# Eviction with bias and GELU in one ScalarE instruction, and an output tail by quarters

**Trace summary.** The page is one execution under the profiler, slowest core; times in us unless marked ns, Lnnn a source line. Parts: engine busy times, 40 slices in busy tenths (PEclk is TensorE's granted clock), DMA queues, the critical chain, the costliest instruction groups (busy, mean ns, idle before and its releaser), DMA issues.

```text
span 7017.0 us, 59897 instructions; the slowest of 8 cores (6972.6 to 7017.0 us)
## 1 busy us (share of the span) xinstructions
PE 5267.7 (75%) x21139; PEld 2146.4 (31%) x21139; DVE 2641.5 (38%) x4063; ACT 1528.1 (22%) x1263; POOL 311.7 (4%) x598
## 2 busy tenths in 40 slices
PE   5177777777877777777777777777777777788878
PEld 1033332333333333333333233333333333333333
DVE  4633334333333333333333333334333333322224
ACT  0022222222122212221222222222222222200100
POOL 0000000000000000000000000000000000000000
PEclk8588888888988888888888888888888888899986
DMA  2055554555554545554554545554554555566631
GB/s 56 1 81 92 98 97 83 96 96 96 93 96 90 96 87 98 94 96 84 98 97 90 94 84 96 96 95 85 97 96 87 97 99 95 96 118 119 125 68 48
DMA packets 91268, 633.59 MB, mean 90 GB/s; under 512 B 10944, under 2 KB 11584, under 8 KB 16736
## 3 DMA queue, kind: packets, MB, share of 16 engines
q0 software_dynamic: 84816, 612.42, 47.9%
q1 hardware_dynamic: 6160, 17.34, 0.7%
HBM read 1233.52 MB, written 8.39 MB: 177 GB/s over the span
## 4 chain that ended last, share of the span: by engine, by line
PE 37%; DVE 27%; ACT 16%; DMA 13%; issue 6%; DVEq 1%; ACTq 0%; POOLq 0%; SPq 0%
PE psarena L687 23%; DVE hbuf L641 9%; DMA wring<-wproj_s 8%; ACT ebuf L573 7%; ACT hbuf L649 6%; PE psarena L633 6%; DVE mxT L566 6%; DVE ebuf L579 4%; DMA wring<-wfc_s 2%; PE psarena L515 2%; DVE acc L711 2%; DVE t_v L708 2%; DMA wring<-wprojs_s 1%; ACT L573 1%; ACT L649 1%
## 5 line engine op out<-in xcount | busy, mean ns | idle before, releaser
L687 PE MATMUL psarena<-hbuf,wring 128*128 128x512 bf16 x9216 | 2253.5, 407 | 775.8 <-ACT ebuf L573 434.2
L633 PE MATMUL psarena<-xn,wring 128*128 128x512 bf16 x9216 | 2187.0, 399 | 254.8 <-DVE hbuf L641 207.4
L687 PEld LDWEIGHTS psarena<-hbuf,wring 128*128 128x128 bf16 x9216 | 937.2, 103 | 2119.0 <-issue 1208.4
L633 PEld LDWEIGHTS psarena<-xn,wring 128*128 128x128 bf16 x9216 | 917.2, 102 | 1544.2 <-issue 610.3
L573 ACT ACTIVATE ebuf<-psarena,negT 128x2048 f32<-128x2048 f32 x256 | 503.7, 1967 | 3940.1 <-DVE negT L568 3939.3
L641 DVE TENSOR_SCALAR hbuf<-psarena,bfc_sb 128x512 bf16<-128x512 f32 x1152 | 865.0, 751 | 306.3 <-PE psarena L633 199.6
L708 DVE TENSOR_TENSOR t_v<-g_sb,psarena 128x512 f32<-128x512 f32 x256 | 176.0, 687 | 2061.4 <-PE psarena L687 2040.4
L566 DVE TENSOR_REDUCE mxT<-psarena 128x1 f32<-128x2048 f32 x256 | 586.7, 2292 | 30.1 <-PE psarena L554 5.7
L649 ACT ACTIVATE hbuf<-hbuf 128x8192 bf16<-128x8192 bf16 x72 | 506.1, 7030 | 402.3 <-DVE hbuf L641 401.6
L554 PE MATMUL psarena<-kg,qg 64*128 64x512 bf16 x1024 | 290.2, 407 | 259.5 <-ACT ebuf L573 259.3
L577 DVE RECIPROCAL recT<-sT 128x1 f32<-128x1 f32 x256 | 41.9, 164 | 1059.5 <-ACT ebuf L573 1059.5
(11 more groups left out here) (89 smaller groups left out, 1223.0 us busy)
## 6 DMA issues: line engine op xcount, KB each, us to landing
wring<-wfc_s POOLq DMA_DIRECT2D x256, 1024.0 KB, 8.3
wring<-wproj_s POOLq DMA_DIRECT2D x256, 1024.0 KB, 8.2
wring<-wfcs_s POOLq DMA_DIRECT2D x32, 1024.0 KB, 8.7
wring<-wprojs_s POOLq DMA_DIRECT2D x32, 1024.0 KB, 9.0
xstage<-x_in SPq DMA_DIRECT2D x16, 512.0 KB, 3.6
out<-ostage SPq DMA_DIRECT2D x16, 512.0 KB, 2.7
ipring<-win_s POOLq DMA_DIRECT2D x8, 512.0 KB, 9.5
wring<-win_s POOLq DMA_DIRECT2D x2, 1024.0 KB, 7.5
```

Source lines behind the costliest of these rows:

```text
L633: tn.matmul(bank(b), mring.tile(cc, ti), xn[:, k * L + t * 512: k * L + t * 512 + 512], start=(k == 0), stop=(k == NC - 1)),
L687: tn.matmul(bank(b), mring.tile(cck, ti), hbuf[:, k * 512:(k + 1) * 512], start=(k == 0 and not seeded), stop=(k == NHC - 1)),
```

**Old kernel.**

| | before |
|---|---|
| time, median of 4 executions | 7015.52 us (7003.29 to 7091.49) |
| profiled execution: its time / span of its slowest core | 7018.54 / 7017.0 us |
| TensorE busy with matmuls | 5267.7 us, 75% |
| VectorE busy | 2641.5 us, 38% |
| ScalarE busy | 1528.1 us, 22% |
| TensorE idle before second-layer matmuls (L687) | 775.8 us, 434.2 of it ended by the exponential L573 |
| TensorE idle before score matmuls (L554) | 259.5 us, 259.3 of it ended by the exponential L573 |
| TensorE idle before first-layer matmuls (L633) | 254.8 us, 207.4 of it ended by the eviction L641 |
| granted TensorE clock, mean of a core | 0.862 to 0.869 |

**Task.**

```python
xn = _layernorm(x, axis=-1)                      # x: (8, 2048, 1024) f32
x = x + attn(xn) + ffn(xn)

# attn: 16 heads of 64
att = einsum('blhd,bmhd->blmh', q, k) * scale
att = softmax(att, axis=2)
opt = einsum('blmh,blhd->blhd', att, v)          # row sums of att times v
return opt @ w_out.T + b_out

# ffn: one shared expert and eight routed ones, hidden size 4096, top 2 by gate
shared = gelu(xf @ Wfc_s + bfc_s) @ Wproj_s + bproj_s
for e in range(8):
    routed += (gelu(xf @ Wfc[e] + bfc[e]) @ Wproj[e] + bproj[e]) * gate[:, e:e+1]
```

**Patch.** In the first FFN layer, one ScalarE activation per bank reads PSUM, adds the bias, applies GELU and writes `hbuf`; VectorE's eviction and the two long GELUs of a unit go. The second layer waits once, for all GELUs of the unit. In the tail the output projection goes token quarter by token quarter, its two weight chunks are streamed once for each quarter, and the transposes and stores of a quarter follow right behind it. Buffers of the attention stage are closed earlier, and the tail waits for the work that used them.

```diff
-    for i in range(2):
-        mseq.append(wout_s[:, i * CHUNK_COLS:(i + 1) * CHUNK_COLS])
+    for tt in range(NTT):
+        for i in range(2):
+            mseq.append(wout_s[:, i * CHUNK_COLS:(i + 1) * CHUNK_COLS])
...
-                    msev = pl.emit("vector", lambda v, b=b, hm=hm, e=e:
-                                   v.tensor_scalar_add(
-                                       hbuf[:, hm * 512:(hm + 1) * 512], bank(b),
-                                       bfc_sb[:, e * 32 + hm: e * 32 + hm + 1]),
-                                   [("pT", last)], inc="pV")
-                    bk.release([b], "pV", msev)
-                if g2 == NHC // 4 - 1 or g2 == NHC // 2 - 1:
-                    half = 0 if g2 == NHC // 4 - 1 else 1
-                    ms_gelu_half[half] = pl.emit(
-                        "scalar", lambda s, half=half: s.activation(
-                            hbuf[:, half * 8192: (half + 1) * 8192],
-                            hbuf[:, half * 8192: (half + 1) * 8192],
-                            AF.Gelu_apprx_tanh),
-                        [("pV", msev)], inc="pS")
+                    msgl = pl.emit("scalar", lambda s, b=b, hm=hm, e=e: s.activation(
+                        hbuf[:, hm * 512:(hm + 1) * 512], bank(b),
+                        AF.Gelu_apprx_tanh,
+                        bias=bfc_sb[:, e * 32 + hm: e * 32 + hm + 1]),
+                        [("pT", last)], inc="pS")
+                    bk.release([b], "pS", msgl)
...
+            ms_gelu_all = pl.cnt["pS"]
...
-                            w = [wready, ("pS", ms_gelu_half[0])] + bk.acquire(b)
+                            w = [wready, ("pS", ms_gelu_all)] + bk.acquire(b)
...
-                            if k == NHC // 2 and i == 0:
-                                w.append(("pS", ms_gelu_half[1]))
...
     stageC.close()
+    stageB.close()
...
-    for m in range(NC):
-        c = op_chunk0 + m // 4
...
-        bs = 0 if m % 2 == 0 else 4
...
+    for tt in range(NTT):
+        for m in range(NC):
+            c = op_chunk0 + tt * 2 + m // 4
+            wready = mring.use(c)
+            b = m
...
+        for tc in range(tt * 4, tt * 4 + 4):
+            slot = ostage[tc % 2]
...
+                msT = pl.emit("tensor", lambda t, cch=cch, tc=tc, b=b: t.transpose(
+                    bank(b, P), acc[:, cch * L + tc * P: cch * L + (tc + 1) * P],
+                    ident[:, :]), w, inc="pT")
...
-    for tc in range(NTC):
-        slot = ostage[tc % 2]
...
```

More of the change, by code:

```diff
@@ L616, in _build_nc @@
                 bk.release([bG], "pV", msgc)
-            ms_gelu_half = [None, None]
             for g2 in range(NHC // 2):
@@ L727, in _build_nc @@
     rh = dsb("rh", [NH, L], F32)
+    ostage = [dsb(f"ostage{i}", [P, D], F32) for i in range(2)]
+    ms_tail_bar = (("pS", pl.cnt["pS"]), ("pV", pl.cnt["pV"]),
+                   ("pT", pl.cnt["pT"]))
     ms_selT = dma("sync", lambda sy: sy.dma_start(
@@ L737, in _build_nc @@
         w0 = [wready, ("pV", ms_xn_all), ("dB", ms_bias)] \
-            + bk.acquire(bs, bs + 1, bs + 2, bs + 3)
+            + bk.acquire(bs, bs + 1, bs + 2, bs + 3) + list(ms_tail_bar)
         lasts = [None] * NTT
@@ L756, in _build_nc @@
                                    bank(bs + tt), b_in_sb[:, 16 + j:17 + j]),
-                               [("pT", lasts[tt])], inc="pV")
+                               [("pT", lasts[tt])] + list(ms_tail_bar),
+                               inc="pV")
             bk.release([bs + tt], "pV", ms_v_all)
@@ L801, in _build_nc @@
             "dG", [("pV", ms_vs_all)])
-    for m in range(NC):
-        c = op_chunk0 + m // 4
-        wready = mring.use(c)
-        bs = 0 if m % 2 == 0 else 4
[L807 to L810, removed]
+    ms_store = {}
+    for tt in range(NTT):
[3 more added lines that the diff above has]
+            b = m
+            w0 = [wready, ("pV", ms_vs_all)] + bk.acquire(b)
+            last = None
+            for k in range(NC):
                 ti = (m % 4) * 8 + k
-                lasts[tt] = pl.emit("tensor", lambda t, c=c, ti=ti, k=k, tt=tt,
-                                    bs=bs: t.matmul(
-                                        bank(bs + tt), mring.tile(c, ti),
+                last = pl.emit("tensor", lambda t, c=c, ti=ti, k=k, tt=tt, b=b:
+                               t.matmul(bank(b), mring.tile(c, ti),
                                         vbuf[:, k * L + tt * 512:
@@ L817, in _build_nc @@
                                         start=(k == 0), stop=(k == NC - 1)),
[L818 to L821, removed]
+                               w0 if k == 0 else (),
+                               inc=("pT" if k == NC - 1 else None))
+            msad = pl.emit("vector", lambda v, m=m, tt=tt, b=b:
                            v.scalar_tensor_tensor(
                                acc[:, m * L + tt * 512: m * L + tt * 512 + 512],
-                               bank(bs + tt), b_out_sb[:, m:m + 1],
+                               bank(b), b_out_sb[:, m:m + 1],
                                acc[:, m * L + tt * 512: m * L + tt * 512 + 512],
                                ALU.add, ALU.add),
[L827 to L831, removed]
+                           [("pT", last)], inc="pV")
+            bk.release([b], "pV", msad)
+            if m == 3 or m == 7:
+                mring.done(c)
+        for tc in range(tt * 4, tt * 4 + 4):
+            slot = ostage[tc % 2]
+            msc = None
+            for cch in range(NC):
+                b = cch % 2
+                w = [("pV", msad)] + bk.acquire(b)
+                msT = pl.emit("tensor", lambda t, cch=cch, tc=tc, b=b: t.transpose(
+                    bank(b, P), acc[:, cch * L + tc * P: cch * L + (tc + 1) * P],
+                    ident[:, :]), w, inc="pT")
+                wv = [("pT", msT)]
+                if tc >= 2:
+                    wv.append((f"dO{tc % 2}", ms_store[tc - 2]))
+                msc = pl.emit("vector", lambda v, s=slot, cch=cch, b=b:
+                              v.tensor_copy(s[:, cch * P:(cch + 1) * P],
+                                            bank(b, P)), wv, inc="pV")
+                bk.release([b], "pV", msc)
+            ms_store[tc] = dma("sync", lambda sy, s=slot, tc=tc: sy.dma_start(
+                out=out_d[tc * P:(tc + 1) * P, :], in_=s[:, :]),
+                f"dO{tc % 2}", [("pV", msc)])
     assert mring.issued == len(mseq), (mring.issued, len(mseq))
```

**Estimate beforehand.** The prediction took VectorE's queued evictions and the long GELUs, not matmuls, to bound the first FFN layer. 7015 - 620 + 15 = 6410 us, put at 6430 for units starting with a projection burst; 8 in 10 between 6290 and 6660.

**Effect.** Run time went down by 6.9%.

The changed kernel takes 0.9312 of the time before (95% interval 0.9293 to 0.9331): 6.9% faster. Its profiled execution took 6517.59 us, 501 us less than the 7018.54 us of the profiled one before.

What follows compares the result with a forecast made beforehand.

Steps and rivals of the forecast that it cites:

- What bounded the unit: First FFN layer: not matmul (7.0 us per chunk) but VectorE's queued evictions and two 7 us GELUs; 86.64 us per unit.
- The new loop: First FFN layer per chunk: ScalarE 8.75 us, about 9.6 with read-outs and hand-offs; TensorE about 9, nearly level.
- The gain of 620 us: First FFN layer: seven steps between a unit's exponentials take 67.2 us instead of 86.64, over 32 units.
- 19.4 us for each of 32 units: First FFN layer: saving per unit, seven steps falling from 86.64 to 67.2 us; 256 exponentials, eight to a unit.
- The allowance of 20 us: FFN units that start with a projection burst: the sum of 6410 us was put at 6430 us.
- The tail: Output projection: moving transposes between quarters wins nothing; 15 us lost to extra eviction waits and lower clock.
- The opposite case: First FFN layer: loads and GELUs not hidden, 13 us per chunk, 4.4 us lost per unit, about 7160 us; chance 0.03.

**Why the prediction was right, and where it was off.**

**What bounded the unit: right.** The prediction said that matmuls do not set the pace of the first FFN layer, but VectorE's evictions, queued behind maximum, exponential and sum of each attention unit, together with two GELUs of 7 us that hold the exponential. The timeline of the kernel before shows both, between an exponential that starts at 3121.91 and the next one at 3132.26, and at the end of the unit (L579 is the sum, L641 the evictions, L566 the maximum, L649 the long GELU):

```profile
3124.42 1.28 DVE L579 TENSOR_SCALAR_CACHE_REDUCE ebuf<-ebuf,recT 128x1024 f32<-128x1024 f32 x1
...
3126.13 3.33 DVE L641 TENSOR_SCALAR hbuf<-psarena,bfc_sb 128x512 bf16<-128x512 f32 x4
...
3129.56 2.29 DVE L566 TENSOR_REDUCE mxT<-psarena 128x1 f32<-128x2048 f32 x1
...
3200.14 7.03 ACT L649 ACTIVATE hbuf<-hbuf 128x8192 bf16<-128x8192 bf16 x1
```

A unit's eight exponentials stand seven steps apart, mostly five of 10.35 us and two of 17.4 us, with the long GELU in them. This is the main cause of the 6.9%: from the first to the last exponential of a unit the kernel took 86.8 us before and takes 68.4 now, 583 us less over 32 units, more than the whole gain of 499 us between the median spans. Runs that did one half showed both at work. With small GELUs but VectorE still evicting the stretch took 81.7 us (median span of four cores 6927 us), with ScalarE evicting but the long GELUs kept 75.6 us (6656 us); on the same cores the kernel before has 6997 us and the changed one 6486 us. The move of the eviction is the larger half: 11.2 us per unit by itself, against 5.1 for small GELUs by themselves, and 18.4 for both.

**The new loop: right for ScalarE, too high for TensorE.** ScalarE was to need about 9.6 us per chunk of 32 first-layer matmuls, two table loads of 1.28 us among them, and TensorE about 9, nearly level with it. The timeline of the changed kernel (start us, us, engine, line, operation; idle time before it and what ended it in brackets):

```profile
2725.62 1.28 ACT L640 ACT_TABLE_LOAD   x1
...
2726.91 3.03 ACT L640 ACTIVATE hbuf<-psarena,bfc_sb 128x512 bf16<-128x512 f32 x4
...
2727.74 8.75 PE L633 MATMUL psarena<-xn,wring 128*128 128x512 bf16 x32 [2.16 <-ACT hbuf L640]
...
2730.01 1.28 ACT L574 ACT_TABLE_LOAD   x1
...
2731.31 1.97 ACT L574 ACTIVATE ebuf<-psarena,negT 128x2048 f32<-128x2048 f32 x1
...
2733.85 1.15 ACT L584 ACTIVATE ebuf<-ebuf,recT 128x1024 f32<-128x1024 f32 x1 [0.48 <-DVE recT L578]
...
2735.17 1.28 ACT L640 ACT_TABLE_LOAD   x1
...
2737.39 7.08 PE L633 MATMUL psarena<-xn,wring 128*128 128x512 bf16 x32
...
2740.32 1.28 ACT L574 ACT_TABLE_LOAD   x1 [0.83 <-DVE negT L569]
```

One round, load to load, is 9.55 us, with ScalarE idle for 0.48 of it; TensorE waited 2.16 us for a GELU to free a bank. Where TensorE was late with its scores, ScalarE waited another 0.83 us, a step of 10.3: 5 x 9.55 + 2 x 10.3 = 68.4 us per unit, where 67.2 was predicted. That the table loads are in this loop, and not hidden, was shown by leaving GELU out: without loads the stretch took 57.7 us and the kernel 6118.35 us. That is 8.2 us a step, and ScalarE then waited 395.5 us for the maximum instead of 147.9, so TensorE sets this pace and its part was put too high, except for chunks at a lower clock (8.75 + 0.98 = 9.7 us with the scores). Because ScalarE's round was the longer one, this cost the forecast little.

**The gain of 620 us: the term that was mis-sized.** The prediction saved 620 us by 19.4 us for each of 32 units. It counted only the seven steps between the exponentials of a unit, and took both ends of the unit as unchanged. Both grew. In front, the first exponential needs a table load that the kernel before did not need there: 10.92 us became 12.20 at the median unit, 46.7 us in all. Behind, the second layer waits for "all GELUs" through ScalarE's running count, which is read after the last attention unit was put in the queue. So it also waits for the row scaling, which no GELU needs: 2.20 us became 3.93, 55.5 us in all. With the count read at the last GELU the 2.20 us came back, but the median span fell by only 22 us, from 6490.7 to 6468.7, because the second layer became 26.6 us longer, its matmuls running at a lower granted clock (0.903 instead of 0.915). The seven steps themselves gave 583 us, not 620. This, less 102 us at the ends, plus 22.5 us that the second layer gave (granted clock 0.915 instead of 0.900), makes about 504 us; the tail took 15 back, and the smaller stages gave 5 (medians by stage, which do not add up exactly to the 499 us). The allowance of 20 us for units that start with a projection burst was not needed: the stretch from the second layer to the next unit, where the bursts are, went from 219.6 to 217.5 us. Together that is why 6517.59 us was measured in the profiled execution and 6430 forecast; the range up to 6660 held it.

**The tail: right in sign, and in size partly by luck.** Nothing was to be won by moving the transposes between the quarters of the output projection, and 15 us lost to eviction waits and a lower clock; the tail took 15.2 us longer. On the slowest cores the transposes cost 70.6 us instead of 71.6: they waited 3.6 us longer, but were busy 4.6 us less. The output projection between them was busy 66.1 us instead of 57.6, a matmul taking 427 ns at the mean instead of 389, and this fits the lower clock: granted were 0.83 to 0.85 in its four stretches, where it had 0.97 before. The other 8.0 us lie in the value projection ahead of it, which the prediction did not count: it was busy 2.6 us longer, and it now waits 6.0 us instead of 0.6, for VectorE to finish the FFN, because the change lets the tail wait for the work that used the closed buffers. The tail was not timed by itself.

**The opposite case (13 us per chunk, about 7160 us): did not come.** It needed the GELUs to queue behind an exponential that waits for the maximum. They do queue, but TensorE has four banks and runs up to a chunk ahead, so the maximum is mostly ready when ScalarE comes to it, as at 2730.01 above: ScalarE waited for it 147.9 us in all, in 96 of 256 cases, and 32 of these, with 95.6 us, are the first exponential of a unit.

By the Trainium skill, "ScalarE: Activation LUTs", section "What ACT_TABLE_LOAD costs", a switch costs 1283 ns and a drain of about 1380 ns, 2.66 us. The trace agrees with the load (1283 ns in every row) and not with the drain: in the timeline above the GELUs end at 2729.94 us, the load starts at 2730.01, and the exponential starts at 2731.31. The Trainium skill's rule on the same page, in "Table sets: the hidden batching unit", is to batch calls by set. Here the mix is faster: with ScalarE evicting, the kernel with long GELUs had 129 loads in front of GELUs and exponentials and a median span of 6656 us, the one with small GELUs 513 loads and 6486 us, because a batch of 7 us stood in front of an exponential that TensorE waited for. Other ways of batching were not tried.

**What to carry to other kernels.**

Look for the loop through in-order engines that sets the distance between two like instructions, and add up what the engine that closes it has to do per round; work moved off that engine counts only until another engine's round is the longer one. When the new pacing engine is found, price the ends of the stage as well as its middle: what the first and the last instruction now wait for. A wait on a running count waits for everything that was queued before the count was read, so read it right behind the instruction that is meant.

**What the runs showed of the hardware.**

In this kernel a table load did not run ahead of the wait of its activation: of the 256 loads in front of an exponential, 96 were held until the maximum was there (147.9 us), and then cost 1.28 us in the open. An Identity with bias between exponentials needed no load and took the same 687 ns as a GELU with bias.

After the 2.16 us in which TensorE waited for a bank, 32 matmuls took 8.75 us instead of 7.08. The stretches of the changed kernel (us, then busy us and instructions of PE, PEld, DVE, ACT and POOL; granted clock; DMA share and GB/s) show that the clock fell:

```profile
2725.50:2727.70 2.20, 0.08 (x1) 0.00 (x0) 1.94 (x4) 2.02 (x4) 0.25 (x1) 1.00 0.62 71
2727.70:2732.20 4.50, 4.46 (x13) 1.69 (x14) 0.72 (x2) 4.23 (x5) 0.00 (x0) 0.62 0.98 197
2732.20:2736.50 4.30, 4.30 (x21) 1.84 (x20) 1.61 (x4) 3.73 (x6) 0.00 (x0) 1.00 0.03 6
```

The granted clock was 0.62 over the first 13 matmuls after the wait, most of that time at the lower level (1.2 GHz), and 1.00 (2.4 GHz) from then on; the chunk took 1.67 us longer. But such a wait does not always cost this. In the same unit a wait as long was followed by a chunk at full speed, and a shorter one by a slow chunk:

```profile
2747.60 7.07 PE L633 MATMUL psarena<-xn,wring 128*128 128x512 bf16 x32 [2.16 <-ACT hbuf L640]
...
2776.26 8.75 PE L633 MATMUL psarena<-xn,wring 128*128 128x512 bf16 x32 [1.52 <-ACT hbuf L640]
```

On this core, the slowest, 40 of the 67 waits for a GELU above 1.9 us were followed by a chunk of 8.75 us, and 24 of the 74 between 1.2 and 1.9 us. What decides it is not shown.
